# The end of self-attention in four overlapped tiles, and cross-attention with deeper buffers and a new order of transfers

### What does this kernel compute?

```python
x = x + self_attention(layernorm(x))            # 16 heads of 64, softmax over the keys, concat @ Wo + bo
x = x + cross_attention(layernorm(x), ctx_768)  # 16 heads of 32, q from x, k and v from the context
x = x + quantised_ffn(layernorm(x))

# cross-attention
q = (x @ Wq).reshape(B, N, HEADS, hd).transpose(0, 2, 1, 3)
k = (context @ Wk).reshape(B, M, HEADS, hd).transpose(0, 2, 1, 3)
v = (context @ Wv).reshape(B, M, HEADS, hd).transpose(0, 2, 1, 3)
attn = softmax(q k^T * scale)
out = (attn v) @ Wo
```

### What does the change do?

In self-attention the last batch's heads are kept in SBUF (in buffers of earlier steps that are free by then) and not sent through `o_raw`. Their parts are split on ScalarE and GpSimd in the last slots, and their products with Wo run there too, for four tiles in four PSUM banks. Behind the last slot come the last product of each tile and then residual, normalisation, transposes and stores of the four tiles, one tile offset from the next. In cross-attention the product comes four slots behind the exponent (AV 3 to 4), `ex` has five buffers and `eh`/`el` four, the output rows four. The weights are loaded in the order keys, queries, values into the five `ex` buffers, and each projection waits for its own alone. The high half of the next batch's input is loaded two slots earlier, ahead of the stacks. The outputs are stored one slot later, behind the stacks.

```diff
+    LAST = N - HP
+    DONE = LAST // HP * NT
...
+        tail_raw = [flat(w_raw[:, m]) for m in range(3)] + [wo_raw[:, :], xr[:, 0], xr[:, 1], on[:, 0], on[:, 1]]
+        tail_low = [(xh if p < DK else xl)[:, 0, p % DK] for p in range(HP)]
+        tail_high = [flat(w[:, p // 6, p % 6 // 2, p % 2]) for p in range(HP)]
+        tail_acc = [pj[:, 0], pj[:, 1], ms[:, :], st[:, 0]]
+        tail_x = [xb[:, 0], xb[:, 1], x1[:, 0], x1[:, 1]]
+        tail_norm = [xm[:, :], xr[:, 0], xr[:, 1], on[:, 0]]
+        tail_turn = [tr[:, 0], tr[:, 1], st[:, 1], ov[:, :]]
+        tail_xo = [xo[:, 0], xo[:, 1], oh[:, 0:DK], oh[:, DK:2 * DK]]
+        tail_xol = [xol[:, 0], xol[:, 1], ol[:, 0:DK], ol[:, DK:2 * DK]]
...
+            def load_residuals():
+                e.wait_ge(dve_xm, DONE)
+                for i in range(2):
+                    e.wait_ge(x1_out[i], 16 * (DONE // 2))
+                for i in range(NT):
+                    e.dma_start(tail_x[i], xd[rows(NT * (B - 1) + i)]).then_inc(res_in, 16)
...
-                if t == 7 and 0 < s <= N:
+                if t == 7 and 0 < s <= LAST:
                     store_heads(s - 1)
+                if t == 4 and s == N - 2:
+                    load_residuals()
...
             for i in range(NT):
-                load_heads(NT * (B - 1) + i)
-                load_residual(NT * (B - 1) + i)
-                if i:
-                    store_residual(NT * (B - 1) + i - 1)
-                if i >= 2:
-                    store_transposed(NT * (B - 1) + i - 2)
-            store_residual(T // P - 1)
-            store_transposed(T // P - 2)
-            store_transposed(T // P - 1)
+                at = rows(NT * (B - 1) + i)
+                e.wait_ge(dve_tx, i + 1)
+                e.dma_start(x1d[at], tail_x[i]).then_inc(tail_out, 16)
+                e.wait_ge(act_tt, i + 1)
+                e.dma_start(env["xn2_hi"][:, :, at], f32(tail_xo[i])).then_inc(tail_out, 16)
+                e.wait_ge(dve_tt, i + 1)
+                e.dma_start(env["xn2_lo"][:, :, at], f32(tail_xol[i])).then_inc(tail_out, 16)
             for i in range(2):
-                e.wait_ge(on_out[i], 16 * (N // 2))
-                e.wait_ge(x1_out[i], 16 * (T // P // 2))
-                e.wait_ge(xo_out[i], 32 * (T // P // 2))
+                e.wait_ge(on_out[i], 16 * (LAST // 2))
+                e.wait_ge(x1_out[i], 16 * (DONE // 2))
+                e.wait_ge(xo_out[i], 32 * (DONE // 2))
+            e.wait_ge(tail_out, 16 * 3 * NT)
...
+            def tail_heads(p):
+                e.wait_ge(dve_on, 2 * (LAST + p) + 2)
+                e.wait_ge(pe_v, N)
+                nc.scalar.activation(tail_high[p], tail_raw[p], ACT.Copy).then_inc(act_th, 1)
+
+            def tail_transposed(i):
+                e.wait_ge(pe_tt, i + 1)
+                e.wait_ge(pe_op, DONE)
+                if i < 2:
+                    e.wait_ge(xo_out[i], 32 * (DONE // 2))
+                nc.scalar.activation(tail_xo[i], tail_turn[i].rearrange("p (k t) -> p k t", t=P),
+                                     ACT.Copy).then_inc(act_tt, 1)
...
+                if s == N - 1 and t < HP - 2:
+                    tail_heads(t)
+                if s == N - 1 and t == 7:
+                    tail_heads(HP - 2)
+            tail_heads(HP - 1)
             for i in range(NT):
-                high_heads(NT * (B - 1) + i)
-                if i:
-                    transposed_out(NT * (B - 1) + i - 1)
-            transposed_out(T // P - 1)
...
+                if n >= LAST:
+                    to = tail_raw[n - LAST][own[h]]
+                    if n >= N - 2:
+                        e.wait_ge(on_out[n % 2], 16 * (LAST // 2))
+                else:
+                    to = on[own[h], n % 2]
+                    if n >= 2:
+                        e.wait_ge(on_out[n % 2], 16 * (n // 2))
+                nc.vector.scalar_tensor_tensor(to, ov[0:HD, :], bv[:, head:head + 1], osb[:, h],
...
+            def tail_residual(i):
+                e.wait_ge(pe_top, i + 1)
+                e.wait_ge(pool_res, i + 1)
+                nc.vector.tensor_tensor(tail_x[i], tail_acc[i], tail_x[i], ALU.add).then_inc(dve_tx, 1)
+
+            def tail_statistics(i):
+                e.wait_ge(dve_tx, i + 1)
+                nc.vector.bn_stats(stats3[:, i], tail_x[i]).then_inc(dve_tst, 1)
+                e.wait_ge(dve_tst, 3 * i + 1)
+                nc.vector.bn_aggr(mv3[:, i], stats3[:, i]).then_inc(dve_tst, 1)
+                e.wait_ge(dve_tst, 3 * i + 2)
+                nc.vector.tensor_scalar(ve3[:, i:i + 1], mv3[:, i, 1:2], EPS, None, ALU.add).then_inc(dve_tst, 1)
+
+            def tail_normalised(i):
+                e.wait_ge(pool_trs, i + 1)
+                if i == 0:
+                    e.wait_ge(pe_xo, DONE)
+                nc.vector.tensor_scalar(tail_norm[i], tail_x[i], mv3[:, i, 0:1], rstd3[:, i:i + 1],
+                                        ALU.subtract, ALU.mult).then_inc(dve_tn, 1)
+
+            def tail_low_out(i):
+                e.wait_ge(act_tt, i + 1)
+                if i < 2:
+                    e.wait_ge(xo_out[i], 32 * (DONE // 2))
+                nc.vector.tensor_tensor(tail_xol[i], tail_turn[i].rearrange("p (k t) -> p k t", t=P),
+                                        f32(tail_xo[i]), ALU.subtract).then_inc(dve_tt, 1)
...
+            e.wait_ge(act_th, HP)
+            nc.vector.tensor_tensor(tail_low[HP - 1], tail_raw[HP - 1], f32(tail_high[HP - 1]),
+                                    ALU.subtract).then_inc(dve_tl, 1)
+            for i in range(NT + 2):
+                if i < NT:
+                    tail_residual(i)
+                if 0 < i <= NT:
+                    tail_normalised(i - 1)
+                if i < NT:
+                    tail_statistics(i)
+                if i >= 2:
+                    tail_low_out(i - 2)
...
+            def tail_bias(i):
+                e.wait_ge(res_in, 16 * NT)
+                nc.gpsimd.tensor_tensor(tail_x[i], tail_x[i], bo[:, :], ALU.add).then_inc(pool_res, 1)
+
+            def tail_low_heads(p):
+                e.wait_ge(act_th, p + 1)
+                nc.gpsimd.tensor_tensor(tail_low[p], tail_raw[p], f32(tail_high[p]),
+                                        ALU.subtract).then_inc(pool_tl, 1)
+
+            def tail_deviation(i):
+                e.wait_ge(dve_tst, 3 * i + 3)
+                nc.gpsimd.tensor_tensor(rstd3[:, i:i + 1], ve3[:, i:i + 1], mhalf[:, 0:1], ALU.pow).then_inc(pool_trs, 1)
...
+                if s == N - 2 and t >= 6:
+                    tail_bias(t - 6)
+                if s == N and t in (1, 2):
+                    tail_bias(t + 1)
+                if s == N - 1 and 0 < t < HP - 1:
+                    tail_low_heads(t - 1)
+                if s == N and t == 0:
+                    tail_low_heads(HP - 2)
             for i in range(NT):
-                j = NT * (B - 1) + i
-                low_heads(j)
-                residual_bias(j)
-                out_deviation(j)
+                tail_deviation(i)
...
+            def tail_product(i, k):
+                e.wait_ge(act_th, k + 1)
+                if k == HP - 1:
+                    e.wait_ge(dve_tl, 1)
+                else:
+                    e.wait_ge(pool_tl, k + 1)
+                if k == 0 and i == 0:
+                    e.wait_ge(act_vt, N)
+                if k == 0 and i == 1:
+                    e.wait_ge(act_va, N)
+                    e.wait_ge(dve_vb, N)
+                if k == 0 and i == 2:
+                    bank_free()
+                if k == 0 and i == 3:
+                    e.wait_ge(act_ex, U * N)
+                high, low = tail_high[k][:, rows(i)], tail_low[k][:, rows(i)]
+                for p, (a, ww) in enumerate(((high, wo_hi), (high, wo_lo), (low, wo_hi))):
+                    last = nc.tensor.matmul(tail_acc[i], a, ww[:, k], start=(k == 0 and p == 0),
+                                            stop=(k == HP - 1 and p == 2))
+                if k == HP - 1:
+                    last.then_inc(pe_top, 1)
+
+            def tail_transposes(i):
+                e.wait_ge(dve_tn, i + 1)
+                e.wait_ge(dve_el, U * N)
+                e.wait_ge(act_ex, U * N)
+                e.wait_ge(dve_on, 2 * N)
+                for k in range(DK):
+                    last = nc.tensor.transpose(tail_turn[i][:, rows(k)], tail_norm[i][:, rows(k)], ident[:, :])
+                last.then_inc(pe_tt, 1)
...
+                if s == N - 1 and t >= 2:
+                    for i in range(2):
+                        tail_product(i, t - 2)
+                if s == N and t < HP - 2:
+                    for i in range(2, NT):
+                        tail_product(i, t)
+                if s == N and t == HP - 2:
+                    for i in range(NT):
+                        tail_product(i, t)
             for i in range(NT):
-                j = NT * (B - 1) + i
-                if i >= 2:
-                    e.wait_ge(dve_x1, j - 1)
```

(180 more changed lines are left out.)

2 lines of the change are left out of this document (removed).

### What did one profiled run look like?

How to read it: one execution, slowest core, us unless ns; L and a number is a source line. 1 busy time by engine, 2 the same in 40 slices (tenths; PEclk the granted TensorE clock), 3 DMA queues, 4 the chain that set the end, 5 groups by cost and what they waited for, 6 DMA issues and landing times. The chain is left out here.

```text
span 3837.9 us, 46817 instructions
## 1 busy us (share of the span) xinstructions
PE 3299.1 (86%) x15056; PEld 2532.2 (66%) x15056; DVE 2607.1 (68%) x4374; ACT 2216.9 (58%) x4049; POOL 1093.3 (28%) x1145
## 2 busy tenths in 40 slices
PE   5899999999999999648888988885769999950899
PEld 4677877777878787535555655543548887740687
DVE  5787878787777777436667766665663359977654
ACT  4676767676767676326666766672132234448765
POOL 1233333333333333215555555563320000000000
PEclk9999999999999999879999999997979999975899
DMA  4443434343434343255555555535642347789875
GB/s 120 131 144 118 142 115 142 114 140 113 140 116 138 116 132 116 67 123 98 107 108 111 90 109 105 105 59 186 227 162 100 111 159 274 274 302 410 274 255 199
DMA packets 281041, 580.63 MB, mean 151 GB/s; under 512 B 24392, under 2 KB 106320, under 8 KB 266464
## 3 DMA queue, kind: packets, MB, share of 16 engines
q1 hardware_dynamic: 268128, 552.47, 48.9%
q10 hardware_dynamic: 12672, 25.17, 1.8%
HBM read 337.40 MB, written 172.79 MB: 133 GB/s over the span
## 5 line engine op out<-in xcount | busy, mean ns | idle before, releaser
L640 POOL TENSOR_SCALAR sa_ex<-sa_ex,sa_rs 128x512 f32<-128x512 f32 x512 | 355.0, 693 | 954.0 <-DVE sa_rs L518 954.0
L1547 DVE TENSOR_REDUCE ca_negm<-ca_mx 128x1 fp32r<-128x512 f32 x512 | 353.0, 690 | 279.2 <-PE ca_mx L1688 271.4
L513 DVE TENSOR_REDUCE sa_nm<-sa_st 128x1 f32<-128x512 f32 x512 | 351.2, 686 | 270.2 <-PE sa_st L747 269.0
L389 ACT ACTIVATE sa_eh<-sa_tr 128x512 fp32r<-128x512 f32 x512 | 305.9, 598 | 295.6 <-PE sa_tr L757 292.5
L704 PE MATMUL sa_pj<-sa_xh,sa_w 128*128 128x512 f32 x1536 | 459.5, 419 | 12.0 <-DVE sa_kl L496 10.1
L1614 POOL TENSOR_TENSOR ca_el<-ca_ex,ca_eh 128x512 fp32r<-128x512 f32 x256 | 373.4, 1459 | 155.3 <-ACT ca_eh L1478 155.2
L382 ACT ACTIVATE sa_ex<-sa_st,sa_nm 128x512 f32<-128x512 f32 x512 | 350.8, 685 | 58.6 <-DVE sa_nm L513 55.4
L522 DVE TENSOR_TENSOR sa_el<-sa_tr,sa_eh 128x512 fp32r<-128x512 f32 x512 | 351.1, 686 | 37.0 <-ACT sa_eh L389 30.1
L1470 ACT ACTIVATE ca_ex<-ca_st 128x512 f32<-128x512 f32 x512 | 297.9, 588 | 64.6 <-PE ca_st L1706 63.0
L757 PE MATMUL sa_tr<-top_ident,sa_ex 128*128 128x128 f32 x2048 | 309.8, 274 | 0.2 <-POOL sa_ex L640 0.2
L757 PEld LDWEIGHTS sa_tr<-top_ident,sa_ex 128*128 128x128 f32 x2048 | 256.6, 141 | 72.8 <-POOL sa_ex L640 3.2
(11 more groups left out here) (225 smaller groups left out, 7577.3 us busy)
## 6 DMA issues: line engine op xcount, KB each, us to landing
sa_w<-w_split SPq DMA_DIRECT2D x56, 1536.0 KB, 7.4
gate<-gu_ev SPq DMA_DIRECT2D x24, 1024.0 KB, 4.4
gu_g<-gate SPq DMA_DIRECT2D x48, 512.0 KB, 4.6
gate<-gu_g SPq DMA_DIRECT2D x48, 512.0 KB, 2.9
up<-gu_ev SPq DMA_DIRECT2D x24, 1024.0 KB, 5.7
md_a<-gate SPq DMA_DIRECT2D x48, 512.0 KB, 5.7
md_b<-up SPq DMA_DIRECT2D x48, 512.0 KB, 7.6
md_da<-gate SPq DMA_DIRECT2D x96, 256.0 KB, 3.1
```

The lines of the kernel that those rows point to most:

```text
L389: nc.scalar.activation(eh[:, v % 2], tr[:, v % 2], ACT.Copy).then_inc(act_eh, 1)
L513: nc.vector.tensor_reduce(nm[:, u % U:u % U + 1], st[:, u % 2], AX_X, ALU.max, negate=True).then_inc(dve_mx, 1)
L640: nc.gpsimd.tensor_scalar(ex[:, u % U], ex[:, u % U], rs[:, u % U:u % U + 1], 1.0, ALU.mult, ALU.mult).then_inc(pool_n, 1)
L1547: nc.vector.tensor_reduce(negm[:, n % 2, qt, h:h + 1], mx[:, m % 2], AX_X, ALU.max, negate=True).then_inc(dve_mx, 1)
```

### How fast was the old version?

| what | value |
|---|---|
| median of three runs | 3837.09 us |
| the profiled execution, its own time | 3839.68 us |
| its span in the trace | 3837.9 us |
| granted TensorE clock, mean over the span | 0.942 |
| TensorE / VectorE / ScalarE / GpSimd busy | 86% / 68% / 58% / 28% |
| last slots of self-attention, 1552 to 1580 us: TensorE busy | 12.12 + 8.29 of 28 us |
| its end, 1580 to 1640 us: TensorE busy, clock | 34.05 of 60 us, 0.72 |
| first instruction of cross-attention | 1647.59 us |
| start of cross-attention, 1640 to 1690 us: TensorE busy | 4.24 + 9.38 of 50 us |
| cross-attention, 1730 to 2600 us: TensorE busy | 756.0 of 870 us |
| last copy of its output rows by ScalarE | 2602.62 us |

### Faster or slower?

The edit saved 3.5% of the run time.

The changed kernel takes 3699.68 us (median of four runs, 3696.55 to 3706.64) against 3835.86 us before (a fourth run is added to the three of the table ahead of the change); the ratio is 0.9646, 95% interval 0.9629 to 0.9664. The profiled execution has a span of 3700.0 us at a mean granted clock of 0.952. That is 136 us less where 74 were forecast, outside the range of 3735 to 3792 us.

The account below looks back on a forecast made before the run. The steady part was taken as bound by TensorE, 87% busy. End of self-attention 32, start of cross-attention 12 and steady part 30 us summed to 74 us less: 3763 us, range 3735 to 3792.

Parts of the forecast that it names:

- the end of self-attention: Close of self-attention: 64 us serial end removed, 20 us left, last slots 12 us longer; 32 us less in sum.
- the start of cross-attention: First projection waits 17.1 us for all ten weights to be split; keys then need only three: 12 us less.
- the steady part: Cross-attention slots, said to be bound by TensorE, 87% busy from 1730 to 2600 us: net 30 us less.
- The depth: Cross-attention: product one slot (1.7 us) later gives back 25 of 51 us of TensorE's waits for exponents' low parts.
- The input load: Cross-attention: loading the earlier half of the next batch's input sooner gives back 12 us, at about 7 us cost.
- the stacks held up: Cross-attention: 1 MB of input now goes ahead of one stack per batch, seven times, costing about 7 us.
- The last slots of self-attention: Some 84 matmuls moved there, 19 us against 7.6 us of idle TensorE, make these slots about 12 us longer.
- what stands behind them: Serial end after self-attention's last heads: from 64 us to 20 us, with four overlapped tiles paced by VectorE.
- The strongest way to a slower kernel: Early input load holds back stacks every batch and last-slot products delay the softmax chain: 3850 us; slower given 0.02.
- A softmax chain delayed by the products in the last slots: End of self-attention: second half of the slower case (3850 us), delay exceeding the serial end's cost; slower given 0.02.

### Why was the prediction wrong?

**The main cause.** Of the 136 us, about 49 came from the end of self-attention and the start of cross-attention, near the 44 that were forecast (32 + 12), and 91 from the slots of cross-attention, where 30 were forecast. More than half of those 91 us came, step by step from the kernel before to the changed one, from two parts to which the prediction gave no term: four buffers for the output rows, and their stores issued behind the stacks. At the depth of the kernel before, with the new start and end and the early input in place, a third and fourth buffer took the time from 3772.2 to 3744.64 us, and then moving the stores took it to 3718.62 us: 54 us in all, and 55 of the slots' 91. The two and the depth belong together. At the changed depth, two rows with early stores took 3794.28 us and four rows with late stores 3699.68 us, so the pair is worth 95 us there, while the greater depth without the pair cost 22 us (3772.2 to 3794.28 us).

**The step that failed: what bounds the slots.** The prediction called the steady part bound by TensorE and took its waits for low parts, input and stacks as all that could be won there, net 30 us. It put at nothing, without a reason, TensorE's wait of 20.3 us for ScalarE's copy of output rows, and with it the two parts of the change that act there, the four buffers and the later stores; with four buffers alone in the kernel before, that wait fell to 4.9 us. It did not look at the waits of the other engines either. ScalarE stood 89.4 us in 18 waits for stores of output rows, seven of them 7 to 10 us long, each behind the 2 MB input load of a batch; the list of its waits shows it. Those 89.4 us are not the price: with four buffers alone in the kernel before, all of them were gone and the kernel was 26 us faster (3811.17 against 3837.2 us), as TensorE still waited 24.9 us for the input at the same place.

**The stores behind the stacks** were not priced at all. The transfer queue runs in order, and before the change it waited 460.8 us in all for ScalarE's copies, the stacks of the next heads behind them. With the stores moved, at the smaller depth, TensorE's wait for the stacks fell from 23.6 to 4.6 us and the kernel from 3744.64 to 3718.62 us. At the changed depth it is a condition rather than a gain: with the stores issued in the slot of their copy, ahead of the stacks, TensorE waited 79.0 us for the stacks and the kernel took 3795.26 us, 96 us more than as changed.

**The depth.** It was said that one slot more would give back 25 of 51 us of waits for the low parts. The waits fell from 51.5 to 10.4 us and the time by 19 us (3718.62 us with the smaller depth). The size of this term is nearly right, and partly by luck. With the smaller depth in the changed kernel TensorE's idle time in the slots was 63.4 us, with the greater 64.5 us: other waits, for the stacks and for ScalarE's copy, took the place of those for the low parts. The time came from 18 us less busy time for the same matmuls (731.29 to 712.89 us), and the runs leave open why. It came only with the stores moved: with the stores ahead of the stacks, the greater depth made the slots 56 us longer (822.8 to 878.6 us).

**The input load.** 12 us less 7 us for the stacks held up was the forecast, net 5. With both halves of the next input loaded behind the stacks, as before the change, the kernel took 3720.56 us, so the early half is worth 21 us. The wait for the stacks did rise, from 25.0 to 32.8 us (23.5 us with both halves late), as said; the term for the input itself was too small, since its whole wait of 24.9 us went.

**Busy time and the clock.** No term of the sum had them. Seen from TensorE, the slots' 91 us are 50 us less idle time (114.4 to 64.5 us) and 41 us less busy time for the same matmuls (753.56 us at a mean clock of 0.96 before, 712.89 us at 1.00 after). In the kernel before TensorE is at the lower of its two levels (1.2 GHz against 2.4) behind each of the seven long pauses of ScalarE, with a granted clock of 0.50 to 0.52 over 4 us; ahead of the one that ends at 1998.74 us it had been busy 3.66 of 8 us (1990 to 1998 us). In the 8 us from 1998 to 2006 us the granted clock is 0.66 and 21 matmuls run where the next 8 us hold 34. So a pause behind which the clock is lower costs more than its own length. Busy time also falls when matmuls run in unbroken rows, where each lasts 0.39 us and one starts every 0.23 us; how much of the 41 us is the clock was not measured apart. The Trainium skill, "TensorE: Matmul & The Clock Gate", Part 1, says that the array goes to 1.2 GHz when it has been idle and back to 2.4 GHz under sustained work; this trace agrees, with matmuls of 0.63 us behind the pause and 0.39 us in dense work.

**What was right.** The last slots of self-attention grew by 11.2 us (12 said) and TensorE's idle time there fell from 7.6 to 3.8 us, as the products fill it; what stands behind them shrank by 45.8 us (44 said), the start of cross-attention by 14.7 us (12 said), as the first projection waits 1.22 us and not 17.13 us. The strongest way to a slower kernel, an input load that holds up the stacks, showed as 8 us of waits and no loss. A softmax chain delayed by the products in the last slots would be part of the 11.2 us, and no more than the forecast for them.

### What carries over to other kernels?

Before summing what the bound engine waits for, list the waits of each other engine in the same stretch and look at the longest single ones: a pause of ScalarE of 7 to 10 us per batch stood behind waits of TensorE of at most 2.3 us. A queue that issues transfers in order is an engine of its own: an issue that waits for a late result holds up all behind it, so put what is needed soonest first and what only frees a buffer last, and give that buffer enough copies. Parts of such a change are not to be priced alone: at the depth of four, late stores with two rows cost 168 us and early stores with four rows 96 us against the kernel that has late stores and four rows. Add up idle and busy time of the bound engine beside its waits: here nearly half of the gain of the slots (41 of 91 us) was busy time of the same matmuls.

### What did the runs show of the hardware?

In the kernel before, a small store issued behind large loads freed its buffer only after they had landed. The 2 KB of `c_sums` issued at 1983.2 us, behind 1.5 MB of stacks and 2 MB of input, took 5.52 us to issue, where the median is 0.46 us, and ScalarE got that buffer only at 1998.74 us, 10 us after the issue had ended. In the changed kernel such an issue still takes up to 6.69 us; with four buffers ScalarE never waits for it. The Trainium skill, "DMA: Bandwidth & Descriptors", section "Queues, rings and completion order", says that each DMA engine takes the descriptors of a ring in order and that a semaphore is raised only after the earlier writes of that engine; the trace agrees, since the store's buffer came free about 2.6 us after TensorE's wait for the input had ended (1996.2 us).

Waits listed by engine do not add up to time: 89.4 us of ScalarE's waits were worth 26 us of time, 40 us of TensorE's waits for the low parts 19 us.
